# Normalizations by halves inside the stages in front of them, shared expert ahead of the blocks, results combined by three engines

**Profiler page.** The page is one execution under the profiler, slowest core; times in us unless marked ns, Lnnn a source line. Parts: engine busy times, 40 slices in busy tenths (PEclk is TensorE's granted clock), DMA queues, the critical chain, the costliest instruction groups (busy, mean ns, idle before and its releaser), DMA issues. The chain is left out here.

```text
span 1186.1 us, 22899 instructions
## 1 busy us (share of the span) xinstructions
PE 1072.2 (90%) x7488; PEld 889.0 (75%) x7488; DVE 840.3 (71%) x1878; ACT 634.5 (53%) x1154; POOL 376.4 (32%) x407
## 2 busy tenths in 40 slices
PE   4899999999999999999999996899387889877995
PEld 4799999999999999999999985655274334477553
DVE  5578778777877877877787765577558675364775
ACT  3566556656656655665665644366122567642661
POOL 4334223413413422331341401833132233405231
PEclk9899999999999999999999996999777899968998
DMA  7900000000000000000000007532235200064234
GB/s 210 194 22 15 1 14 15 13 0 13 13 0 13 13 0 13 13 1 12 0 0 1 1 1 276 142 98 82 89 80 101 57 2 3 2 259 123 82 94 129
DMA packets 39636, 65.19 MB, mean 55 GB/s; under 512 B 7254, under 2 KB 30646, under 8 KB 38422
## 3 DMA queue, kind: packets, MB, share of 16 engines
q1 hardware_dynamic: 33686, 52.70, 16.7%
q0 software_dynamic: 5376, 11.17, 2.9%
q10 hardware_dynamic: 512, 0.53, 0.2%
HBM read 39.95 MB, written 17.87 MB: 49 GB/s over the span
## 5 line engine op out<-in xcount | busy, mean ns | idle before, releaser
L448 ACT ACTIVATE a_pt_hi<-a_t_ps 128x512 fp32r<-128x512 f32 x256 | 139.3, 596 | 108.0 <-PE a_t_ps L649 107.6
L525 DVE TENSOR_REDUCE a_neg_max<-a_s_ps 128x1 f32<-128x1024 f32 x128 | 156.1, 1220 | 37.3 <-PE a_s_ps L175 37.0
L533 DVE TENSOR_TENSOR a_pt_lo<-a_t_ps,a_pt_hi 128x512 fp32r<-128x512 f32 x256 | 164.2, 683 | 8.0 <-ACT a_pt_hi L448 1.0
L339 POOL TENSOR_TENSOR a_rrms<-a_msq,a_minus_half 128x8 f32<-128x8 f32 x32 | 52.5, 1640 | 333.4 <-DVE a_msq L509 333.4
L173 PE MATMUL a_pv_ps<-a_pt_hi,a_v_hi 128*128 128x256 f32 x512 | 154.6, 302 | 1.0 <-DVE a_ot_lo L539 1.0
L502 DVE CUSTOM_DVE_ANT_0 a_junk<-a_qkv 128x128 f32<-128x128 f32 x256 | 99.1, 387 | 78.7 <-ACT a_qkv L412 72.5
L436 ACT ACTIVATE a_probs<-a_s_ps,a_neg_max 128x1024 f32<-128x1024 f32 x128 | 143.6, 1122 | 4.1 <-DVE a_neg_max L525 4.1
L175 PE MATMUL a_pv_ps<-a_pt_hi,a_v_lo 128*128 128x256 f32 x512 | 144.3, 282 | 0.0
L174 PE MATMUL a_pv_ps<-a_pt_lo,a_v_hi 128*128 128x256 f32 x512 | 144.1, 282 | 0.0
L412 ACT ACTIVATE a_qkv<-a_mm_ps 128x384 f32<-128x384 f32 x124 | 61.0, 492 | 154.7 <-PE a_mm_ps L175 154.7
L649 PE MATMUL a_t_ps<-m_ident,a_probs 128*128 128x128 f32 x1024 | 132.9, 272 | 0.1
(11 more groups left out here) (260 smaller groups left out, 2413.5 us busy)
## 6 DMA issues: line engine op xcount, KB each, us to landing
moe_w_sb<-in_w SPq DMA_DIRECT2D x8, 1408.0 KB, 11.8
sorted_rows_moe<-a_blank SPq DMA_DIRECT2D x8, 771.0 KB, 19.9
moe_xg<-sorted_rows_moe SPq DMA_DIRECT2D x48, 128.5 KB, 2.1
a_w_raw<-in_w_qkv SPq DMA_DIRECT2D x16, 384.0 KB, 3.0
moe_w_sb<-in_w2a SPq DMA_DIRECT2D x2, 2048.0 KB, 23.0
moe_rows<-results SPq DMA_DIRECT2D x16, 256.0 KB, 5.0
a_wo_raw<-in_w_o SPq DMA_DIRECT2D x1, 2048.0 KB
moe_w_sb<-in_w2b SPq DMA_DIRECT2D x2, 768.0 KB, 16.1
```

Of the source, the lines that this page charges most:

```text
L339: nc.gpsimd.tensor_tensor(rrms[:, tiles, :].rearrange("p t c -> p (t c)"), msq[:, tiles, :].rearrange("p t c -> p (t c)"), minus_half[:, : ...
L448: nc.scalar.activation(pt_hi[J % 2][:, 4 * a:4 * a + 4, (t % 2) * P:(t % 2 + 1) * P], t_ps[a][:, :, :], ACT.Copy).then_inc(p_hi_out, 1)
L525: nc.vector.tensor_reduce(neg_max[:, q:q + 1], s_ps[q][:, :], AX.X, ALU.max, negate=True).then_inc(s_max, 1)
L533: nc.vector.tensor_tensor(pt_lo[t // 2 % 2][where], t_ps[a][:, :, :], f32(pt_hi[t // 2 % 2][where]), ALU.subtract).then_inc(p_lo_out, 1)
```

**Timings so far.**

| quantity | value |
|---|---|
| median of 3 runs (lowest to highest) | 1188.1 us (1187.47 to 1195.46) |
| the profiled execution, its own time | 1187.79 us |
| its span | 1186.1 us |
| granted TensorE clock, mean of the span | 0.943 |
| busy: PE, DVE, ACT, POOL | 1072.2, 840.3, 634.5, 376.4 us |

**Reference program.**

```python
x = x + _L0_attn_a_ref(_layernorm(x, axis=-1), ...)
x = x + _L0_ffn_ref(_layernorm(x, axis=-1), ...)
x = x + _L0_attn_b_ref(_layernorm(x, axis=-1), ...)
x = x + _L0_ffn_ref(_layernorm(x, axis=-1), ...)
# _L0_ffn_ref: DIM 256, INTER 176, 16 experts, TOP_K 2, shared expert of width 352
scores = jax.nn.softmax(t @ gate_w.T, axis=-1)
weights, indices = jax.lax.top_k(scores, TOP_K)
for e in range(N_EXPERTS):
    w_e = jnp.sum(jnp.where(indices == e, weights, 0.0), axis=-1)
    y = y + _swiglu(t, w1[e], w3[e], w2[e]) * w_e[:, None]
z = _swiglu(t, sw1, sw3, sw2)
return (y + z).reshape(shape)
```

**Modification.** A class `Norm` holds a normalization in pieces that other stages call. The norm in front of the first mixture moves into the first attention's block, the one in front of the second attention into the first mixture's block, and the one in front of the second mixture into the output projection's block (now a function of its own). Each handles tiles 0 to 3 and then 4 to 7. ScalarE writes half of the normalized rows. The subtraction of the largest gate value moves with the norm. All eight tiles of the shared expert run ahead of the blocks, with `u_ps` and `x_ps[0]`, `h_ps[1]` as two sets of banks. Behind the blocks one result of each token is read by ScalarE's queue and scaled by ScalarE; GpSimd adds it (in all tiles in the first mixture, in the odd ones in the second), and VectorE adds the other. In the first mixture the loading of the expert weights starts in the mixture's own block; in the second it starts in the output projection's block. The zeros of `w2_sb` come from GpSimd instead of ScalarE.

The pieces of the norm:

```diff
+class Norm:
...
+    def variance(self, chain, h):
+
+        for t in range(4 * h, 4 * h + 4):
+            last = self.nc.vector.bn_aggr(self.mv[:, t, :], self.m.stats[:, t, :])
+        chain(last)
+        four = slice(4 * h, 4 * h + 4)
+        self.nc.vector.tensor_scalar(self.veps[:, four], self.mv[:, four, 1], LN_EPS, None, ALU.add)\
+            .then_inc(self.var_ready, 1)
+
+    def root(self, pool, h):
+        pool.wait_ge(self.var_ready, h + 1)
+        four = slice(4 * h, 4 * h + 4)
+        self.nc.gpsimd.tensor_tensor(self.rstd[:, four], self.veps[:, four], self.minus_half[:, :], ALU.pow)\
+            .then_inc(self.rstd_ready, 1)
+
+    def even_rows(self, dve, h):
+
+        dve.wait_ge(self.rstd_ready, h + 1)
+        four = slice(4 * h, 4 * h + 4)
+        self.nc.vector.scalar_tensor_tensor(out=self.shift[:, four], in0=self.mv[:, four, 0], scalar=-1.0,
+                                            in1=self.rstd[:, four], op0=ALU.mult, op1=ALU.mult)\
+            .then_inc(self.shift_set, 1)
+        for t in (4 * h, 4 * h + 2):
+            self.nc.vector.tensor_scalar(self.xn[:, t, :], self.m.x[:, t, :], self.mv[:, t, 0:1],
+                                         self.rstd[:, t:t + 1], ALU.subtract, ALU.mult).then_inc(self.even_set, 1)
+
+    def odd_rows(self, act, h):
+        act.wait_ge(self.shift_set, h + 1)
+        for t in (4 * h + 1, 4 * h + 3):
+            self.nc.scalar.activation(self.xn[:, t, :], self.m.x[:, t, :], ACT.Identity, bias=self.shift[:, t:t + 1],
+                                      scale=self.rstd[:, t:t + 1]).then_inc(self.odd_set, 1)
+
+    def turn(self, pe, u, bank):
+        pe.wait_ge(self.even_set, u + 1)
+        pe.wait_ge(self.odd_set, u + 1)
+        for e in range(NE):
+            for j in range(2):
+                last = self.nc.tensor.transpose(bank[:, e, j * P:(j + 1) * P],
+                                                self.xn[:, 2 * u + j, e * P:(e + 1) * P], self.m.ident[:, :])
+        last.then_inc(self.turned, 1)
+
+    def high(self, act, u, bank, plain):
+
+        act.wait_ge(self.turned, u + 1)
+        if plain:
+            self.nc.scalar.activation(self.m.xnt[:, :, self.pair(u)], bank, ACT.Copy)
...
+    def less_max(self, dve, out):
+
+        dve.wait_ge(self.logits, NT // 2)
+        lg = out[:, 0:NT * EXPERTS].rearrange("p (t e) -> p t e", e=EXPERTS)
+        self.nc.vector.tensor_reduce(self.key[:, :], lg, AX.X, ALU.max).then_inc(self.key_set, 1)
+        dve.wait_ge(self.key_set, 1)
+        self.nc.vector.tensor_tensor(self.shifted[:, :, :], lg,
+                                     self.key[:, :].unsqueeze(2).broadcast_to([P, NT, EXPERTS]), ALU.subtract)
```

Their use in the first attention, in the mixture, and in the output projection (waits and renamed arguments left out in part):

```diff
+            norm.root(pool, 1)
+            norm.low_of_plain(pool, 0)
+            norm.low_of_plain(pool, 1)

...
+            def statistics(j):
+                dve.wait_ge(op_out, 4 * HA - 3 + j)
+                for t in (2 * j, 2 * j + 1):
+                    last = nc.vector.bn_stats(m.stats[:, t, :], m.x[:, t, :])
+                return last
+
             pt_out(8 * HA - 1, NT - 1)
             o_out(4 * HA - 2, 2)
+            invert(HA - 1, 1)
+            project(HA - 1, 1, 0, last_bank(0))
+            project(HA - 1, 1, 1, last_bank(1))
+            statistics(0)
+            chain(statistics(1))
+            norm.variance(chain, 0)
             o_out(4 * HA - 1, 3)
-            invert(HA - 1, 1)
-            for j in range(4):
-                project(HA - 1, 1, j, last_bank(j))
-                dve.wait_ge(op_out, 4 * HA - 3 + j)
-                for t in (2 * j, 2 * j + 1):
-                    nc.vector.bn_stats(m.stats[:, t, :], m.x[:, t, :])
+            project(HA - 1, 1, 2, last_bank(2))
+            project(HA - 1, 1, 3, last_bank(3))
+            norm.even_rows(dve, 0)
+            statistics(2)
+            chain(statistics(3))
+            norm.variance(chain, 1)
+            norm.even_rows(dve, 1)
+            for u in range(2, 4):
+                norm.low(dve, u, turn_bank[u])
+            norm.less_max(dve, gate_bank)
...
             transpose_p(8 * HA - 1, NT - 1, None)
             pv_head[0] = HA - 1
             pv_half(4 * HA - 2, 2, 1, 1)
+            for j in range(2):
+                project(HA - 1, j, last_bank(j), last=True)
             pv_half(4 * HA - 1, 3, 0, 1)
             pv_half(4 * HA - 1, 3, 1, 1)
-            for j in range(4):
+            for j in range(2, 4):
                 project(HA - 1, j, last_bank(j), last=True)
-
-
-def mixture(nc, scope, tag, m, w13, w2a, w2b, shared, more=(), store=None):
+            pe.wait_ge(s_exp, 8 * HA)
+            norm.turn(pe, 0, turn_bank[0])
+            norm.turn(pe, 1, turn_bank[1])
+            norm.gates(pe, 0, gate_bank)
+            norm.gates(pe, 1, gate_bank)
+            norm.turn(pe, 2, turn_bank[2])
+            norm.turn(pe, 3, turn_bank[3])
+            norm.gates(pe, 2, gate_bank)
+            norm.gates(pe, 3, gate_bank)
...
+def mixture(nc, scope, tag, m, w13, w2a, w2b, shared, rows0, norm, front=None, more=(), store=None):
...
     def load_weights(sp):

-        if "sync" in more:
-            more["sync"](sp)
         for c in range(4):
             es = slice(4 * c, 4 * c + 4)
             sp.dma_start(w13_sb[:, es, :, :], w13[:, es]).then_inc(w_in, 16)
         sp.dma_start(w2_sb[:, :, 0, :], w2a).then_inc(w_in, 16)

-    def zero_rows(act):
-        blank = m.ident[:, 0:1].unsqueeze(2).broadcast_to([P, EXPERTS, E])
-        nc.scalar.activation(w2_sb[:, :, 1, :], blank, ACT.Copy, scale=0.0).then_inc(w2_zero, 1)
-
-    def gate_pair(u):
-
-        for t in (2 * u, 2 * u + 1):
-            for e in range(NE):
-                last = nc.tensor.matmul(x_ps[0][:, t * EXPERTS:(t + 1) * EXPERTS], m.xnt[:, e, t * P:(t + 1) * P],
-                                        shared.gate[:, e, :], start=e == 0, stop=e == NE - 1)
-        last.then_inc(logits, 1)
-
-    with ExitStack() as inner:
-        layer_norm(nc, inner, f"{tag}_ln", m, xn=xn, split_f32=True, per_pair=gate_pair,
-                   more={"sync": load_weights, "scalar_first": zero_rows})
-
+    def zero_rows(pool):
+        nc.gpsimd.memset(w2_sb[:, :, 1, :], 0.0).then_inc(w2_zero, 1)
+
+    def load_rest(sp):
+        sp.wait_ge(w2_zero, 1)
+        sp.dma_start(w2_sb[0:R2, :, 1, :], w2b).then_inc(w_in, 16)
+
+    if front is not None:
+        front(load_weights, zero_rows, load_rest)
+
+    rows_sb = [rows0, sb("rows1", [P, NT, W])]
+    xn = rows_sb[0][:, :, 0:E]
+    x_ps = [ps("x_ps0", [P, 512])]
     G = [P, NT, EXPERTS]
-    shifted, prob, rest = sb("shifted", G), sb("prob", G), sb("rest", G)
+    shifted, prob, rest = norm.shifted, sb("prob", G), sb("rest", G)
     G2 = [P, 2, NT, EXPERTS]
     pick, hit2 = sb("pick", G2), sb("hit2", G2)
...
     x_out, stored, chain_sem = sem("x_out"), sem("stored"), sem("chain")
-    EARLY = 6
+    results = m.ys[0:2 * N].rearrange("(p t i) c -> p i t c", t=NT, i=2)
+
+
+    up_ps = [u_ps, [x_ps[0], h_ps[1]]]
+
+
+    by_pool = list(range(NT)) if store is None else list(range(1, NT, 2))
+    if store is None:
+        norm2 = Norm(nc, m, m.inner(scope, "norm2"), rows_sb[0][:, :, 0:E])
...

-            sp.wait_ge(w2_zero, 1)
-            sp.dma_start(w2_sb[0:R2, :, 1, :], w2b).then_inc(w_in, 16)
+            if front is None:
+                load_weights(sp)
+                load_rest(sp)
...
             sp.wait_ge(b_stored[1], 16 * (BLOCKS // 2))
-            results = m.ys[0:2 * N].rearrange("(p t i) c -> p i t c", t=NT, i=2)
             for h in range(NT // 2):
                 tiles = slice(2 * h, 2 * h + 2)
-                for i in range(2):
-                    sp.dma_start(back[i][:, tiles, :], results[:, i, tiles, :]).then_inc(gathered[h], 16)
+                sp.dma_start(back[0][:, tiles, :], results[:, 0, tiles, :]).then_inc(gathered[h], 16)
...
             steps_of_blocks(pool, send)
             for b in range(BLOCKS - 2, BLOCKS):
                 send(b, b % 4)
+            if store is None:
+                norm2.halves(pool)
+            for n, t in enumerate(by_pool):
+                pool.wait_ge(scaled, n + 1)
+                if n == 0:
+                    pool.wait_ge(y_out, NT)
+                nc.gpsimd.tensor_tensor(m.x[:, t, :], m.x[:, t, :], back[1][:, t, :], ALU.add).then_inc(helped, 1)
+                if store is None and t == NT - 3:
+                    norm2.root(pool, 0)
+            if store is None:
+                norm2.root(pool, 1)

...

-            def shared_tile(t):
+            def shared_silu(t):
                 act.wait_ge(a_mm, t + 1)
                 after(act, h_out, t - 1)
-                nc.scalar.activation(gated[t % 2][:, :], u_ps[0][:, 0:F], ACT.Silu).then_inc(silu_out, 1)
+                nc.scalar.activation(gated[t % 2][:, :], up_ps[t % 2][0][:, 0:F], ACT.Silu).then_inc(silu_out, 1)
+
+            def shared_high(t):
                 act.wait_ge(h_t, t + 1)
                 after(act, y_mm, t - 1)
```

(222 more changed lines are left out.)

106 lines of the change are left out of this document (57 added, 49 removed).

**Estimate beforehand.** Outside the first attention, three serial joints and two block loops were taken to set the end, the change acting only on the joints. 5 + 5 + 5 - 2 = 13 us, from 1188 to 1175 us, range 1167 to 1184.

**After the run.** The edit hardly moved the run time (-0.34%).

| quantity | before | after |
|---|---|---|
| median of 20 runs each (lowest to highest) | 1187.86 us (1184.13 to 1195.46) | 1184.8 us (1178.79 to 1191.14) |
| ratio after / before | | 0.9966, interval 0.9952 to 0.998 |
| the profiled execution, its own time | 1187.79 us | 1187.48 us |
| its span | 1186.1 us | 1185.7 us |
| granted TensorE clock, mean of the span | 0.943 | 0.939 |

The account below looks back on a forecast made before the run.

Parts of the forecast that it names:

- the weight load at the start of the first mixture: First mixture: expert weights start loading later but still land before the blocks; no cost of its own was charged.
- The first joint: First attention to first mixture: only two tile pairs and one barrier stay behind the last tile, 12 us not 17, 5 less.
- The shared tiles: Before each mixture's blocks: two more tiles would cost 6.6 us, but the second bank set lets TensorE overlap; 1 us charged.
- The strongest way to the other side: Second banks give nothing, mixtures wait 6.6 us more each, GpSimd adds cancel 4 us: 15 gained, 17 lost, 1190 us.
- The joint behind the first mixture: First mixture to second attention: three engines start when results land and halve the normalization, 5 us less.
- The joint in front of the second mixture: Second attention to second mixture: the same saving as at the first joint, 5 us less.
- The end: Tail behind the last block of the second mixture: left unchanged.

**Why the prediction was wrong.**

The forecast was 1175 us: 5 us gained at each of three joints, 1 us lost in each mixture. The time was 1184.8 us, against 1187.86 before. The joints are those between first attention and first mixture, between first mixture and second attention, and between second attention and second mixture.

**The main cause is the weight load at the start of the first mixture.** The forecast said that the expert weights "start later but still land before the blocks", priced that at nothing, and kept the 4 us from the last scatter's issue to the blocks as they were. The step that failed is that the load was judged by its own deadline alone, and not by what it runs beside. Before, the second attention's weights (1032 KB) and then the expert weights (8448 KB) were loaded from 718 us on, during the norm, and the DMA engines were full until about 750 us, half way through the scatters (740 to 761 us). The last scatter landed 2.5 us after its issue. With the norm inside the attention, the same load starts with the mixture's own block, about 728 us, expert weights first, and keeps the engines full until about 762 us, beside all 16 scatters (736 to 756 us). The last scatter then takes 7.9 us to land (the median of 16 is 7.2 instead of 3.7). TensorE idles 4.20 us, and the clock falls to 0.50 (1.2 GHz), so that the first block products take 2.62 and 2.12 us instead of 1.40. From the first selection step to the first transposes of hidden rows in the blocks it takes 45.06 us instead of 36.95: 8.1 us lost where 1 was charged, and the whole gain of the joint in front with it. With only a quarter of the expert weights loaded, the code otherwise equal, that stretch was 38.93 us and the ratio went from 0.9966 to 0.991: 6.1 of the 8.1 us are the load's, and the other 2.0 go with the shared tiles. With the late load alone put into the kernel before, it became slower by a ratio of 1.005, with 43.77 us in that stretch. How much of this the expert weights do and how much the second attention's weights behind them, which are the last to land, no run shows. The expert weights themselves did land before the blocks, as forecast, but with little room: in the kernel with the late load alone their last transfer landed at 767.2 us, the last scatter at 767.7.

The Trainium skill, DMA: Bandwidth & Descriptors, section "Queues, rings and completion order", says that each DMA engine takes turns between the queue rows it has work for, a packet at a time. By that rule a scatter is neither held behind the whole load nor free of it, and the landing times agree: in the kernel before 8.6 us for the first scatter, beside the load, and 2.5 for the last, behind it; with the late load a median of 7.0 and 7.2 us.

**The first joint, forecast 5 us: right in size.** 4.8 us were gained (732.98 to 728.14 us); in the three other profiles with the new norm the selection starts at 726.2 to 726.9 us. From the end of the attention's last add to the selection it takes 14.4 us in all four, against 17.0 before. The rest comes from an earlier last add, 713.7 us instead of 716.0, where the statistics no longer stand between the adds. No run parts the halves from the barrier that went. The gain was lost again one stage further on.

**The shared tiles, charged 1 us a mixture: mis-sized, 2 to 3 us in most profiles.** The pace stayed 3.3 us a tile with two bank sets (751.33 to 754.64), but the first two hidden tiles follow each other at once. From the last selection step (the slots) to the end of the shared tiles, eight take 26.9 us and six took 24.4. In the first mixture this is hidden behind the late scatters; with only a quarter of the weights loaded it shows, as 2.0 us. In the second mixture the stretch from selection through all blocks is 101.35 us in the profile of the changed kernel, 0.3 more than before, but 103.60 and 104.10 us in the two other kernels with eight tiles ahead. There the blocks began at 1.2 GHz, with a first product of 2.39 and 2.58 us instead of 1.40, so the 0.3 is luck of that one execution. Placed behind the blocks, the same two tiles cost more: with them put back in both mixtures, the joint behind the first mixture was 4.6 us longer and the end 2.7 us, and that kernel stood at a ratio of 0.999. The strongest way to the other side, that the tiles cost 6.6 us twice, did not happen.

**The joint behind the first mixture, forecast 5 us: mis-sized, 3.6 us.** The forecast gave the gain to three engines starting together and to the halves of the norm. It is the two shared tiles, no longer there, that carry it: with them put back it is 4.6 us longer (32.32 against 27.72), longer than in the kernel before (31.35). The three engines carry nothing: with VectorE combining alone it was 28.12 us. In the first mixture GpSimd's adds of 128x256 take 0.63 to 1.09 us, VectorE's multiply-adds beside them 0.46 to 0.94 instead of 0.48, and all of it begins behind the split of the second attention's weights, which ScalarE now does only after it has issued its read-backs. The Trainium skill, GPSIMD Engine Reference, section "1. Specifications", says that GpSimd shares its SBUF interfaces with VectorE and that VectorE instructions with two SBUF inputs contend with it. The multiply-adds are such instructions, and the trace agrees: 0.46 to 0.94 us beside GpSimd's adds, 0.48 without them.

**The joint in front of the second mixture, forecast 5 us: mis-sized, 2.3 us.** From the end of the output projection's last add to the selection it took 12.2 us instead of 16.9, so that 4.8 us were gained there, by the same means as at the first joint. But that add comes about 2.5 us later behind the last output tile of the attention. One visible part is the idle time in front of the projection's first transposes, 3.12 us instead of 2.36; TensorE's new waits of 0.58 and 0.93 us for VectorE, which now does norm work between the adds, are another. No run isolated these.

**The end, forecast unchanged: 2.7 us gained.** From the last block's copy to the end 22.43 us became 19.73. Two shared tiles no longer stand in front of the combining, and two queues read the results back. The tiles carry the gain: with the two tiles put back and the two queues and three engines kept, this stretch took 22.45 us.

**Attention 2, not in the forecast.** In the profiled execution it took 4.7 us longer, and the clock fell once to a mean of 0.78 over 20 us. Of the three other profiles with this change, one has the same fall, and two have 1.00 in that stretch and are 1 us shorter there than the kernel before. So it is at least not in every execution; whether the change makes it more frequent is open. Without it the stretches of the trace add up to a gain of 5 to 6 us, and the measured ratio stands for 4.

**What to carry to other kernels.**

When a stage is folded into the one in front of it, list the transfers that it hid, and ask what they will run beside when they start later. Being in time for their own reader is not enough: the last of the small indirect transfers on the critical path slowed from 2.5 to 7.9 us beside a bulk load. Look at that last landing, and not at the median. When work can stand in one of two places, price both: two shared tiles ahead of the blocks cost 2 to 3 us a mixture, and behind them 4.6 us in one mixture and 2.7 in the other. And before a third engine is given part of a short elementwise job, price its operation and the slowdown of the engine beside it: here 16 operations of 0.48 us on one engine were as quick as three engines together.

**What the runs showed of the hardware.**

- An indirect scatter of 128 rows of 1 KB took 2.5 us to land where the bulk load was over, and 8.6 us (the first in the kernel before) and 7.9 us (the last in the changed kernel) beside it. The medians of 16 were 2.7 us with a quarter of the load, 3.7 us where the load was over half way through them, and 7.0 to 7.4 us with all of it. The issuing pace on GpSimd, 0.96 us and 0.30 between, did not change.
- An idle time of 4.20 us of TensorE in front of the blocks was followed by 1.2 GHz for some 6 us; one of 1.21 us in the first mixture of the kernel before was not, but one of 1.25 us in its second mixture was (a first product of 2.38 us). The Trainium skill, TensorE: Matmul & The Clock Gate, section "Part 1: The HAM clock gate", names two levels of the clock, 1.2 and 2.4 GHz, and puts the lower one where the engine is idle; the 0.50 and 1.00 of the windows agree.
- Idleness does not explain every fall. In two of three profiles with eight shared tiles ahead of the second mixture's blocks the clock fell by the last tile, with idle times of 1.2 us at most close before it. In attention 2 it fell to a mean of 0.77 and 0.78 over 20 us in two profiles of six, with TensorE 17.6 and 19.1 us of the 20 busy, and the attention took 3 to 6 us longer.
